# Where the causal mask of slots 8 to 15 is added: from TensorE to VectorE, with every engine's order of work searched anew

**Profile.** One profiled execution on the slowest core, in us unless ns is written; L12 is line 12 of the kernel. 1 busy time (PEld: TensorE's weight loads), 2 busy tenths in 40 slices (PEclk: granted clock), 3 DMA queues, 4 the chain that ended last, 5 costly groups with the idle time before them and its releaser, 6 DMA issues.

```text
span 246.1 us, 4873 instructions; the slowest of 8 cores (242.1 to 246.1 us)
## 1 busy us (share of the span) xinstructions
PE 209.4 (85%) x1282; PEld 112.0 (46%) x1282; DVE 185.8 (76%) x445; ACT 125.0 (51%) x164; POOL 102.9 (42%) x206
## 2 busy tenths in 40 slices
PE   0003877876999999999999999999999899999983
PEld 0002754442556454545455454454644455455431
DVE  0599989789799798999795698777859557645643
ACT  2377999994698428806443507770165204031040
POOL 0459854437253843560416604523553260222400
PEclk9999999999899999999999999999999999999998
DMA  4999999969429776559774063550440415041124
GB/s 110 298 332 292 277 210 203 252 115 252 119 89 227 244 173 190 130 160 250 198 100 131 0 136 81 151 106 4 129 83 5 128 27 189 1 128 37 51 85 170
DMA packets 40681, 36.08 MB, mean 147 GB/s; under 512 B 32720, under 2 KB 32848, under 8 KB 40656
## 3 DMA queue, kind: packets, MB, share of 16 engines
q1 hardware_dynamic: 38880, 32.78, 48.8%
q0 software_dynamic: 1344, 2.64, 7.2%
q10 hardware_dynamic: 432, 0.37, 0.5%
HBM read 22.16 MB, written 8.39 MB: 124 GB/s over the span
## 4 chain that ended last, share of the span: by engine, by line
PE 69%; DMA 12%; issue 6%; DVE 4%; POOL 3%; ACT 3%; SPq 1%; DVEq 1%; POOLq 0%; ACTq 0%
PE psq L468 44%; PE psb L513 15%; DMA xm<-x 9%; PE psf L498 3%; DMA kT<-ktok 3%; PE psb L527 2%; PE psb L544 1%; PE ptr L444 1%; DVE gm L691 1%; DVE st L626 1%; ACT z2tok L889 1%; PE ptr L451 1%; POOL lexp L369 1%; PE psq L472 1%; POOL hnb L362 1%
## 5 line engine op out<-in xcount | busy, mean ns | idle before, releaser
L468 PE MATMUL psq<-kT 128*128 128x512 bf16 (+6 forms) x672 | 129.3, 347 | 7.6 <-DVE kT L642 2.8
L468 PEld LDWEIGHTS psq<-kT 128*128 128x128 bf16 x672 | 62.7, 101 | 65.3 <-issue 12.7
L659 DVE TENSOR_REDUCE cmax<-psq 128x1 f32<-128x512 f32 (+3 forms) x84 | 47.3, 578 | 12.6 <-PE psq L468 12.0
L513 PE MATMUL psb<-wTb,z2T 128*128 128x512 bf16 x224 | 50.6, 379 | 0.0
L369 POOL TENSOR_TENSOR lexp<-cE,lsub 128x8 f32<-128x8 f32 x15 | 27.2, 1813 | 39.9 <-DVE lsub L712 39.8
L513 PEld LDWEIGHTS psb<-wTb,z2T 128*128 128x128 bf16 x224 | 21.4, 98 | 23.7
L856 ACT ACTIVATE gm<-xm,nb,rs 128x1024 f32<-128x1024 f32 x15 | 18.5, 1233 | 20.7 <-DMA y<-gm 7.8
L889 ACT ACTIVATE z2tok<-gm,hnb,hrs 128x1024 bf16<-128x1024 f32 x15 | 18.4, 1234 | 19.5 <-POOL hnb L362 19.5
L896 ACT ACTIVATE tgTb<-psf 128x128 bf16<-128x128 f32 x16 | 4.4, 272 | 45.2 <-PE psf L518 45.2
L444 PE MATMUL ptr<-tablesb,ktok 128*128 128x128 bf16 x96 | 9.2, 255 | 14.4 <-DVE ktok L636 12.4
L856 ACT ACTIVATE go<-xo,nb,rs 128x1024 f32<-128x1024 f32 x16 | 19.7, 1231 | 3.2 <-POOL nb L310 3.2
(11 more groups left out here) (113 smaller groups left out, 250.7 us busy)
## 6 DMA issues: line engine op xcount, KB each, us to landing
xm<-x SPq DMA_DIRECT2D x15, 512.0 KB, 6.3
xo<-x SPq DMA_DIRECT2D x15, 512.0 KB, 8.8
y<-gm SPq DMA_DIRECT2D x15, 512.0 KB, 2.9
wTb<-wt POOLq DMA_DIRECT2D x2, 1024.0 KB, 15.5
xo<-x SPq DMA_DIRECT2D x2, 256.0 KB, 7.9
y<-gm SPq DMA_DIRECT2D x2, 256.0 KB, 2.1
kT<-ktok SPq DMA_TRANSPOSE x20, 3.7
ugb<-ug POOLq DMA_DIRECT2D x1, 272.0 KB, 8.7
```

Source lines behind the costliest of these rows:

```text
L468: mm = e.matmul(psq[:, n % 3, 0:w + ema], kT[:, c, own_col(m):own_col(m) + 128], kT[:, c, first - ema:first + w], start=(c == 0), stop=(c ...
L513: e.matmul(ps[:, o, :], z2T[:, m % 2, c, :], wTb[:, c, 512 * o:512 * o + 512], start=(c == 0), stop=False, skip_group_check=True)
L659: e.reduce_max(cmax[:, m, j:j + 1], psq[:, n % 3, ema:ema + 128 * tiles], axis=AX.X).then_inc(q_red, 1)
```

**Old kernel.**

| what | value |
|---|---|
| timed runs, median (range) | 247.26 us (245.85 to 247.66) |
| profiled execution, its own time | 247.6 us |
| its span, first to last instruction, on the slowest core (core 6) | 246.1 us |
| TensorE matmuls busy | 209.4 us (85%) |
| VectorE busy | 185.8 us (76%) |
| ScalarE busy | 125.0 us (51%) |
| GpSimd busy | 102.9 us (42%) |

**Computes.**

```python
y = layernorm(x)
out = gelu(y)
out_norm = out / norm(out)
sim_past = where(strictly_lower_triangle, out_norm @ out_norm.T, -2.0)
seq_sim = max(sim_past, axis=-1)            # token 0 uses ema_sim
ema_sim = out_norm @ ema_norm
gate = 1 - alpha + alpha * exp(-tau * (w * seq_sim + (1 - w) * ema_sim))
x = x + out * gate
z = layernorm(x)
x = x + z @ weight.T + (1/16) * lora(z, softmax(z @ gate_w.T))
```

**Modification.** For slots 8 to 15 the ninth matmul is gone. VectorE adds the mask tile (bf16, in SBUF) in place to the 128 diagonal columns in PSUM, waits for its own addition, and then takes the maximum as before. Sixteen steps are concerned, two for each slot. Slots 0 to 7 keep the matmul. The lists of SyncE, GpSimd, TensorE, VectorE and ScalarE are all in a new order, and some copies and normalisations change between VectorE (D) and ScalarE (A). The numbers of calls stay as they were.

```diff
@@ -19,11 +19,12 @@
-
-
-NORM = "DDDDDAAAAAAADADAAAADADADDDAADDAD"
-EVAC = "DADADDDDAA--------------------DA"
-ZEVAC = "AAAD----------A"
+MASKDVE = 8
+
+
+NORM = "DDADADDDAADADAAAAAAADADDDAAADADD"
+EVAC = "ADDDAADAAA--------------------AA"
+ZEVAC = "AAAA----------D"
 KMOVE = "PPPPPPPPPPSSSSSSSSSSSSSSSSSSSSPP"
 ZMOVE = "PPPPSSSSSSSSSSP"
...
@@ -163,6 +164,7 @@
     d_kt, d_zt = [sem(f"d_kt{i}") for i in range(4)], [sem(f"d_zt{i}") for i in range(2)]
     k_tr, k_evac = sem("k_tr"), {"D": sem("k_evac_dve"), "A": sem("k_evac_act")}
 
+    q_msk = sem("q_msk")
     q_mm, q_red, q_ecol, q_max = sem("q_mm"), sem("q_red"), sem("q_ecol"), sem("q_max")
 
     g_first, g_pre, g_exp, g_gate = sem("g_first"), sem("g_pre"), sem("g_exp"), sem("g_gate")
...
@@ -259,18 +261,18 @@
-        load_own(3); load_other(3); load_own(4); load_other(4); load_own(5); load_own(6)
-        load_other(5); load_other(6); load_own(7); load_other(7); load_other(8); load_own(8)
-        load_other(9); load_own(9); key_move(5, 0); key_move(5, 1); load_other(10); load_own(10)
...
+        load_own(3); load_other(3); load_own(4); load_other(4); load_own(5); load_other(5)
+        load_own(6); load_other(6); load_own(7); load_other(7); load_own(8); key_move(5, 0)
+        load_own(9); load_other(8); key_move(5, 1); load_own(10); load_other(9); load_own(11)
+        key_move(6, 0); load_other(10); store(0); load_other(11); key_move(6, 1); key_move(7, 0)
+        key_move(7, 1); load_other(12); store(1); key_move(8, 0); key_move(8, 1); load_own(12)
+        load_other(13); load_own(13); z_move(4); key_move(9, 0); store(2); load_other(14)
...
@@ -467,8 +469,8 @@
             for c in range(NCHUNK):
                 mm = e.matmul(psq[:, n % 3, 0:w + ema], kT[:, c, own_col(m):own_col(m) + 128],
                               kT[:, c, first - ema:first + w], start=(c == 0),
-                              stop=(c == NCHUNK - 1 and not diagonal), skip_group_check=True)
-            if diagonal:
+                              stop=(c == NCHUNK - 1 and (not diagonal or m >= MASKDVE)), skip_group_check=True)
+            if diagonal and m < MASKDVE:
                 mm = e.matmul(psq[:, n % 3, w + ema - 128:w + ema], ident, masko if s else maskm,
                               start=False, stop=True, skip_group_check=True)
             mm.then_inc(q_mm, 1)
...
-        similarity(14, 3); lora_gate(10); key_transposes(15, 0); base(10); gated_transpose(10)
-        similarity(14, 4); similarity(14, 5); key_transposes(15, 1); lora_gate(11); lora_out(10)
-        similarity(14, 6); similarity(14, 7); similarity(15, 0); gated_transpose(11)
-        similarity(15, 1); lora_gate(12); base(11); similarity(15, 2); similarity(15, 3)
-        lora_out(11); similarity(15, 4); gated_transpose(12); similarity(15, 5); similarity(15, 6)
-        lora_gate(13); base(12); z_transposes(14); lora_out(12); gated_transpose(13)
-        similarity(15, 7); lora_gate(14); similarity(15, 8); base(13); gated_transpose(14)
-        lora_out(13); base(14); z_half(0); z_half(1); lora_out(14); lora_gate(15); base_half(0)
...
+        similarity(14, 0); base(9); similarity(14, 1); lora_out(9); similarity(14, 2)
+        lora_gate(10); similarity(14, 3); key_transposes(15, 0); similarity(14, 4)
+        similarity(14, 5); gated_transpose(10); similarity(14, 6); similarity(14, 7); lora_gate(11)
+        base(10); lora_out(10); key_transposes(15, 1); similarity(15, 0); base(11)
+        gated_transpose(11); similarity(15, 1); lora_out(11); lora_gate(12); similarity(15, 2)
+        base(12); gated_transpose(12); similarity(15, 3); lora_gate(13); z_transposes(14)
+        lora_out(12); similarity(15, 4); similarity(15, 5); gated_transpose(13); similarity(15, 6)
+        lora_gate(14); similarity(15, 7); similarity(15, 8); base(13); lora_out(13)
+        gated_transpose(14); base(14); z_half(0); z_half(1); lora_out(14); lora_gate(15)
+        base_half(0); gated_transpose(15); base_half(1); lora_half(0); lora_half(1)
...
@@ -656,6 +658,11 @@
                     e.wait_ge(c_dve, 7)
                     e.tensor_copy(ec0[:, :], psq[:, n % 3, 0:1]).then_inc(g_first, 1)
                 e.tensor_scalar(ecB[:, m:m + 1], psq[:, n % 3, 0:1], nB[:, :], None, ALU.mult).then_inc(q_ecol, 1)
+            if m >= MASKDVE and t0 + tiles == m + 1:
+                w = 128 * tiles + ema
+                e.tensor_tensor(psq[:, n % 3, w - 128:w], psq[:, n % 3, w - 128:w], masko if s else maskm,
+                                ALU.add).then_inc(q_msk, 1)
+                e.wait_ge(q_msk, 2 * (m - MASKDVE) + 1 + (j == len(STEPS[m]) - 1))
             e.reduce_max(cmax[:, m, j:j + 1], psq[:, n % 3, ema:ema + 128 * tiles], axis=AX.X).then_inc(q_red, 1)
 
@@ -779,68 +786,67 @@
             e.scalar_tensor_tensor(hm, psb[:, o, :], 1.0, hm, ALU.bypass, ALU.add).then_inc(t_add, 1)
 
         e.memset(ones[:, :], 1.0)
...
-        key_evac(3, 0); key_evac(3, 1); slot_max(1); h_stats(0); step_max(2, 1); moments(6, 0)
-        slot_max(2); h_moments(0); gate_power(1); step_max(3, 0); moments(6, 1); stats(7, 0)
-        stats(7, 1); step_max(3, 1); gate_mix(1); gate_power(2); moments(7, 0); moments(7, 1)
-        stats(8, 0); step_max(3, 2); h_add(1); step_max(4, 0); h_stats(1); slot_max(3)
-        logit_max(0); gate_mix(2); gate_power(3); stats(8, 1); logit_sub(0); h_add(2)
-        step_max(4, 1); h_moments(1); h_stats(2); exp_sum(0); exp_rec(0); step_max(4, 2); gated(0)
-        stats(9, 0); step_max(4, 3); gate_mix(3); h_moments(2); step_max(5, 0); normalise(6, 0)
...
+        normalise(2, 1); first_max(); stats(6, 1); step_max(1, 0); normalise(3, 0); gate_power(0)
+        step_max(1, 1); normalise(3, 1); stats(7, 0); slot_max(1); key_evac(3, 0); moments(6, 0)
+        gate_mix(0); moments(6, 1); step_max(2, 0); gate_power(1); h_add(0); step_max(2, 1)
+        h_stats(0); slot_max(2); gate_mix(1); step_max(3, 0); h_moments(0); stats(7, 1)
+        step_max(3, 1); step_max(3, 2); moments(7, 0); gate_power(2); slot_max(3); h_add(1)
+        moments(7, 1); gate_power(3); h_stats(1); step_max(4, 0); stats(8, 0); normalise(5, 0)
+        logit_max(0); gate_mix(2); h_moments(1); logit_sub(0); gate_mix(3); step_max(4, 1)
...
```

More of the change, by code:

```diff
@@ L261, in sp_program @@
         load_own(0); load_other(0); load_own(1); load_other(1); load_own(2); load_other(2)
-        load_own(3); load_other(3); load_own(4); load_other(4); load_own(5); load_own(6)
-        load_other(5); load_other(6); load_own(7); load_other(7); load_other(8); load_own(8)
-        load_other(9); load_own(9); key_move(5, 0); key_move(5, 1); load_other(10); load_own(10)
[L265 to L273, removed]
+        load_own(3); load_other(3); load_own(4); load_other(4); load_own(5); load_other(5)
[4 more added lines that the diff above has]
+        load_other(13); load_own(13); z_move(4); key_move(9, 0); store(2); load_other(14)
+        load_own(14); key_move(9, 1); key_move(10, 0); store(3); z_move(5); key_move(10, 1)
+        load_own(15); load_other(15); z_move(6); store(4); key_move(11, 0); key_move(11, 1)
+        store(5); z_move(7); key_move(12, 0); store(6); z_move(8); key_move(12, 1); key_move(13, 0)
+        z_move(9); store(7); key_move(13, 1); store(8); key_move(14, 0); z_move(10)
+        key_move(14, 1); z_move(11); z_move(12); store(9); store(10); store(11); z_move(13)
+        store(12); store(13); store(14); store_half(0); store_half(1)
         for i in range(NXM):
@@ new lines, in pool_program @@
+        floor1(1, 1); inverse1(1, 0); lora_weights(); inverse1(1, 1); var(3); rstd(3); shift(3)
+        floor1(2, 0); inverse1(2, 0); var(4); rstd(4); floor1(2, 1); inverse1(2, 1); shift(4)
+        base_weights(0); var(5); base_weights(1); floor(3); rstd(5); inverse(3); shift(5)
+        gate_exp(0); floor(4); gate_exp(1); inverse(4); var(6); rstd(6); h_var(0); h_rstd(0)
+        h_shift(0); shift(6); gate_exp(2); var(7); gate_exp(3); floor(5); inverse(5); h_var(1)
+        h_rstd(1); h_shift(1); softmax_exp(0); rstd(7); shift(7); floor(6); h_var(2); inverse(6)
@@ L559, in pe_program @@
[L559 to L564, removed]
@@ new lines, in pe_program @@
+        z_transposes(2); gated_transpose(1); similarity(6, 0); similarity(6, 1); lora_out(1)
+        z_transposes(3); lora_gate(2); similarity(6, 2); similarity(6, 3); similarity(7, 0)
+        gated_transpose(2); similarity(7, 1); similarity(7, 2); lora_gate(3); similarity(7, 3)
+        base(2); similarity(7, 4); similarity(8, 0); lora_out(2); gated_transpose(3)
+        similarity(8, 1); similarity(8, 2); similarity(8, 3); similarity(8, 4); lora_gate(4)
+        similarity(8, 5); base(3); similarity(9, 0); lora_out(3); similarity(9, 1)
@@ new lines, in pe_program @@
+        similarity(9, 2); similarity(9, 3); gated_transpose(4); similarity(9, 4); base(4)
+        lora_out(4); similarity(9, 5); similarity(10, 0); lora_gate(5); similarity(10, 1)
```

(145 more changed lines are left out.)

99 lines of the change are left out of this document (32 added, 67 removed).

**Estimate beforehand.** The prediction took TensorE as the limit from about 80 us to the tail, and summed 247.26 - 0.9 (mask matmuls) + 0.3 (tail) - 1.0 (new orders) = 245.7 us, with a range of 242.8 to 249.3 us.

**Outcome.** Slower: a run takes 1.5% more time than it did.

The kernel after took 250.9 us (median of 4 runs, 249.96 to 252.42), beside 247.46 us for the kernel before (median of 4, 245.85 to 248.21). The ratio is 1.015, with a 95% interval of 1.0111 to 1.0189. The prediction was 245.7 us. Some runs of every kernel fall in a slower state, with a lower granted clock on one die, and all ratios leave such runs out, so that a ratio can differ a little from the quotient of two medians.

A forecast was written before the change was run, and what follows sets the result against it.

The forecast's parts named there:

- the term for the new orders: Between 40 and 80 us: key_move(5, 0) listed ahead of load_own(9) wins 1 to 2 us, counted as 1.0 us; called less certain.
- what holds that move: First key move by DMA: held mainly by normalise(5, 0), which still follows the load that ends at 50.4 us.
- TensorE's saving: TensorE's full stretch, slots 8 to 15: sixteen mask matmuls leave, at 0.055 us each, saving 0.9 us.
- The addition on VectorE: Sixteen mask additions on VectorE, 0.45 us each with the wait, 7 us in all, within its idle time from 130 to 220 us.
- little of it should reach TensorE: Diagonal steps: three psq banks let TensorE run two steps ahead, so VectorE's additions should hardly delay it.
- The tail: Last diagonal step, behind which slot 15's gate waits: the addition adds about 0.3 us.
- The prediction's other side: Slots 8 to 15: VectorE releases psq banks 0.25 us late at sixteen steps, early gain lost, 250 us; over 1% slower: 0.12.

**Why the prediction was wrong.**

**The main cause.** The new order of the lists made GpSimd reach its first DMA issue, the load of the gate weights, at about 22 us instead of 14.5 us. There GpSimd stands still for 3.7 to 5.7 us on every core before the issue, and behind it in its list wait the `inverse1` calls, the reciprocal norms without which no key of slot 1 can be normalised. With that one call put back near its old place, and everything else of the change kept, the kernel took 248.04 us against 248.2 us for the kernel before: a ratio of 1.0002 (0.9966 to 1.0038) instead of 1.015 (1.0111 to 1.0189). The stand is worth about 1.5%, or 3.7 us, the whole measured loss. The profiled spans agree: the median core took 244.2 us with the load early and 247.6 us with it late.

**How 4 us there reach the end.** TensorE is full from 120 us on (60.00 us busy of 60 between 120 and 180), so it can't make up for a late start. On the slowest cores the first normalise of slot 1 ran at 27.9 us instead of 25.1, and TensorE did 9.6 us of work between 20 and 40 us instead of 13.3 (medians of the eight cores, the kernel after against the same kernel with the load issued early). The first `h_add`, the residual addition behind the first gate, begins at 44.4 us instead of 41.2.

**The step that failed** was the term for the new orders. The prediction counted a gain of 1.0 us between 40 and 80 us, from a key move that no longer sits behind a load, and put no price on the first 40 us, although all five lists differ there. What it left at nothing measured 2.2%, or 5.4 us: a ratio of 1.015, against 0.993 with the first 39 us in the old order and the new lists behind them. Of this the stand is 1.5%. The gain that it counted didn't come either. In the kernel after, the first key move came late: in the kernel before it was issued at 53.6 us, in the kernel after at 57.55 us, because the load ahead of it in SyncE's list now went out at 46.24 us instead of 40.34, behind the later h_add. These times are of the slowest core of each kernel; by the medians of the eight cores the key move was issued at 51.9 and at 57.0 us. The rows are the queue of SyncE in the kernel after:

```profile
46.24 0.33 SPq L231 DMA_DIRECT2D xm<-x  x1
57.55 1.33 SPq L245 DMA_TRANSPOSE kT<-ktok  x1
```

The prediction had rightly named what holds that move, a normalise that VectorE runs behind the statistics of that load, but assumed that the load would keep its time. And where the load did keep it, the gain was still missing: with the old start in front of the new lists the key move went out at 52.2 us, against 51.9 in the kernel before, and TensorE was busy for 34.6 us between 40 and 80 us, against 35.2 (medians of the eight cores). Getting the move out from behind one load gained nothing: on the slowest core it now waited for the normalise, which ended at 53.4 us, and in the kernel before the load had gone out at 53.2 us.

**The start as such.** The stand is not all that the new start loses. Without it the first h_add is still at 41.2 us, against 37.4 before. With the old start in front of the new lists the kernel took 246.79 us, a ratio of 0.993 (0.9886 to 0.9974), against 1.0002 (0.9966 to 1.0038) for the new start without the stand. So the new order of the start costs about 0.7% more, by two intervals that just touch, and the rest of the change gains 0.7%. The prediction's 0.6% (245.7 of 247.26) is near that, but by luck: the 1.0 us between 40 and 80 us isn't in it. With the old start the gain shows as less idle time of TensorE between 120 and 220 us (0.15 us instead of 1.04) and as a shorter tail (18.0 us instead of 18.7), and neither was forecast.

**The masks.** TensorE's saving was sized at 0.9 us for sixteen mask matmuls; no run measures it by itself, but in the kernel after, nothing between 120 and 220 us eats it up (0.04 us idle). The addition on VectorE was estimated at 0.45 us with its wait, and takes 0.29 us by itself and 0.39 us with the wait. That little of it should reach TensorE held with the new lists, but not with the old ones: with the masks moved and the old lists kept, the kernel took 249.21 us, a ratio of 1.0042 (1.0012 to 1.0072), and TensorE, idle for 0.01 us between 120 and 180 us before, was idle there for 0.9 us on the median core and for 1.2 us on the slowest, 0.97 us of it on a key move. That the additions delay the normalise ahead of that move was not isolated.

**The tail.** Here the prediction added 0.3 us, for the addition in front of slot 15's gate, and that size holds. With only the masks moved, the time from the last similarity matmul's start to the end of the span grew from 18.7 to 19.15 us; with the new lists it is 17.8 us with the masks on TensorE and 18.0 us with them on VectorE (medians of the eight cores). The kernel after has a shorter tail than the kernel before (18.1 us, 231.7 to 249.8, against 18.7 us, 227.4 to 246.1, on the slowest cores) because the new lists take 0.9 us off it, which wasn't forecast.

**The rival.** The prediction's other side, 250 us by a late release of psq banks, named nearly the right time for the wrong reason. (Its own terms give a little more: 247.26 - 0.9 + 0.3 + 16 x 0.25 = 250.7 us.) No similarity matmul of the slowest core waited for a bank between 120 and 220 us.

**Why a first issue stands at 22 us stays open.** Two things are shown, each by one profiled run on all eight cores. It is the first issue and not the place: with the gate weights early, a second load in the same place, at 21.4 us, stood for nothing. And it isn't one certain load: with the lora weights first, they stood, for 2.6 to 4.3 us. The moment counts as well, since a first issue at 14 to 16 us had 0 to 0.2 us of idle time marked "issue" ahead of it. In the three kernels whose first issue comes at 22 us, it begins 0.8 to 1.4 us after a fetch of 8,192 bytes of program text has ended, on all 24 cores. That points to program text that GpSimd needs and doesn't have yet, but the same fetches occur in the kernels without a stand, where GpSimd runs on through them; the link is argued and not shown. The trace shows fetches of 8,192 bytes on the ring of these two, and of 16,384 bytes on a second ring. The Trainium skill, "Advanced Engine Details and Errata", section "ISA Cache", gives an engine's program cache only two lines, of 16 KB each, with a size that can be configured; the trace agrees that text comes in blocks, but on the first ring they are half as large.

One rival is that VectorE holds up GpSimd. The trace speaks against it. On core 2 of the kernel after GpSimd stood from 21.7 to 27.37 us, and VectorE had nothing to do from 26.50 us on, so nothing of VectorE's explains the last 0.9 us. And the second issue at 21.4 us, in the same place, stood for nothing although VectorE was at the same statistics. The Trainium skill, "SBUF — State Buffer", section "SBUF: two separate sides", warns that VectorE in a two-port mode keeps GpSimd from writing the descriptors of its DMAs; by that rule the stand should end with VectorE's work, and here it outlasted it by 0.9 us. First GpSimd, then VectorE on that core:

```profile
27.37 0.76 POOL L292 DMA_DIRECT2D ugb<-ug  x1 [5.67 <-issue]
```

```profile
26.30 0.20 DVE L632 BATCH_NORM_AGGREGATE mv<-st 128x2 f32<-128x12 f32 x1
30.25 0.75 DVE L638 TENSOR_SCALAR ktok<-go,inv 128x1024 bf16<-128x1024 f32 x1 [3.75 <-POOL inv L321]
```

**What to carry to other kernels.**

When every list is reordered, walk the start first: with the critical engine full from the middle on, a delay in the first 40 us goes straight to the end, and the gain behind it (0.7% here) is easily smaller. A DMA issue was not free here for the engine that made it, 0.76 us on GpSimd and up to 6.0 us of standing ahead of the first; put an engine's first one where nothing urgent is queued behind it, and look in the trace for idle time marked "issue" ahead of it. When a forecast moves one call out from behind another, check what else holds it: here a second wait ended as late, and nothing was gained. When a change bundles an idea with a new order, time the idea under the old order and the new order under the old start before judging either: here one call out of some 900 made the whole loss.

**What the runs showed that was not expected.**

- GpSimd's first DMA issue had 0 to 0.2 us of idle time ahead of it at 14 to 16 us (five kernels) and 2.6 to 6.0 us when GpSimd came to it at 21 to 24 us (three kernels, either load); a second issue at 21.4 us had none.
- The end of that stand follows a fetch of program text by 0.8 to 1.4 us on 24 of 24 cores, over fetches that end from 23.6 to 27.1 us.
- An in-place addition of a 128x128 bf16 tile to float32 in PSUM took 0.29 us on VectorE, and 0.39 us to the start of the instruction that waits for it, while the matmul that it replaces delayed the next one by 0.05 to 0.06 us only.
